# A projection and its rotated twin in adjacent PSUM banks, multiplied by their tables in one VectorE instruction

## The edit

The two products' output buffers become one buffer, with the cosine and the sine product of a step side by side. A step's projection and twin go to banks 0 and 1, or 2 and 3, where they went to banks 0 and 2, or 1 and 3. VectorE multiplies both by their tables in one instruction of 2x260 or 2x320 columns.

```diff
-        qcos = carve3(2, CW)
-        qsin = carve3(2, CW)
+        qrot = carve(4 * CW).rearrange("p (s a n) -> p s a n", s=2, a=2)
+        qcos, qsin = qrot[:, :, 0, :], qrot[:, :, 1, :]
...
-                pe.matmul(ps[:, st % 2, 0:c1 - c0], w_qkv[l][:, col:col + P], hs[:, c0:c1], start=True, stop=True)
-                pe.matmul(ps[:, 2 + st % 2, 0:c1 - c0], w_rot[l][:, col:col + P], hs[:, c0:c1],
+                bank = 2 * (st % 2)
+                pe.matmul(ps[:, bank, 0:c1 - c0], w_qkv[l][:, col:col + P], hs[:, c0:c1], start=True, stop=True)
+                pe.matmul(ps[:, bank + 1, 0:c1 - c0], w_rot[l][:, col:col + P], hs[:, c0:c1],
                           start=True, stop=True).then_inc(s["qk_ps"], 1)
...
-                act.activation(qsq[:, st % SQUARES, 0:width], ps[:, st % 2, 0:width], ACT.Square).then_inc(s["sq_ok"], 1)
+                act.activation(qsq[:, st % SQUARES, 0:width], ps[:, 2 * (st % 2), 0:width], ACT.Square).then_inc(s["sq_ok"], 1)
...
-                dve.tensor_tensor(qcos[:, st % 2, 0:c1 - c0], ps[:, st % 2, 0:c1 - c0], tables[l][:, t, c0:c1], ALU.mult)
-                dve.tensor_tensor(qsin[:, st % 2, 0:c1 - c0], ps[:, 2 + st % 2, 0:c1 - c0], tables[l][:, t + 1, c0:c1],
-                                  ALU.mult).then_inc(s["halves_ok"], 1)
+                dve.tensor_tensor(qrot[:, st % 2, :, 0:c1 - c0], ps[:, 2 * (st % 2):2 * (st % 2) + 2, 0:c1 - c0],
+                                  tables[l][:, t:t + 2, c0:c1], ALU.mult).then_inc(s["halves_ok"], 1)
```

## What the kernel has to compute

```python
def _layer(x, wqkv, qs, ksc, wo, lg, lb, w1, b1, w2, b2):
    h = shift_token(x)
    q, k, v = jnp.split(h @ wqkv, 3, axis=-1)
    q, k, v = (to_heads(q), to_heads(k), to_heads(v))      # 8 heads of 64
    q = l2norm(q) * qs
    k = l2norm(k) * ksc
    # rotary_xpos
    q = q * cos * scale + rotate_half(q) * sin * scale
    k = k * cos / scale + rotate_half(k) * sin / scale
    o = local_attention(q, k, v)                           # windows of 64
    x = x + o @ wo
    ...
```

## Baseline

| | |
|---|---|
| time, median of 3 runs | 522.79 us (521.91 to 522.85) |
| profiled execution, its own time | 522.4 us |
| its span, slowest core | 520.5 us (cores 514.6 to 520.5) |
| PE busy | 408.2 us, 78% |
| VectorE (DVE) busy | 426.8 us, 82%, 789 instructions |
| ScalarE (ACT) busy | 344.2 us, 66% |
| GpSimd (POOL) busy | 344.2 us, 66% |
| granted TensorE clock, mean of each core | 0.950 to 0.954 |

### Profiler output for the unedited kernel

How to read it: one execution, slowest core, us unless ns; L and a number is a source line. 1 busy time by engine, 2 the same in 40 slices (tenths; PEclk the granted TensorE clock), 3 DMA queues, 4 the chain that set the end, 5 groups by cost and what they waited for, 6 DMA issues and landing times. The chain is left out here.

```text
span 520.5 us, 7128 instructions; the slowest of 8 cores (514.6 to 520.5 us)
## 1 busy us (share of the span) xinstructions
PE 408.2 (78%) x2110; PEld 252.4 (48%) x2110; DVE 426.8 (82%) x789; ACT 344.2 (66%) x590; POOL 344.2 (66%) x267
## 2 busy tenths in 40 slices
PE   5989339777777777777777777788997988998986
PEld 3733235444444444444444444446555966556863
DVE  1573989999999999999999999965677856587843
ACT  2105738888888888888888888871456843535831
POOL 1340079999999999999999999961542422352320
PEclk9979657999999999999999999998897999998999
DMA  8600643333333333333333333000630000030000
GB/s 226 172 1 19 236 162 135 127 122 121 122 122 123 122 121 123 122 123 121 122 122 123 123 124 126 31 2 0 223 81 2 1 1 0 3 81 1 1 1 23
DMA packets 15883, 46.97 MB, mean 90 GB/s; under 512 B 2275, under 2 KB 5014, under 8 KB 15462
## 3 DMA queue, kind: packets, MB, share of 16 engines
q1 hardware_dynamic: 15670, 46.20, 26.6%
q0 software_dynamic: 176, 0.33, 0.4%
HBM read 44.11 MB, written 0.57 MB: 86 GB/s over the span
## 5 line engine op out<-in xcount | busy, mean ns | idle before, releaser
L1402 POOL TENSOR_TENSOR arena<-arena 128x836 f32<-128x836 f32 x128 | 252.1, 2019 | 36.6 <-DVE arena L1101 36.6
L1143 DVE TENSOR_TENSOR_SCAN arena<-ps,arena 128x580 f32<-128x580 f32 x128 | 181.9, 1421 | 2.4
L822 ACT ACTIVATE ps<-arena 128x1024 f32<-128x1024 f32 x128 | 143.6, 1122 | 43.4 <-DVE arena L1143 32.3
L535 PE MATMUL ps<-ident,arena 128*128 128x128 f32 x512 | 82.1, 284 | 69.5 <-DVE arena L1143 53.5
L542 PE MATMUL ps<-arena,ident 128*128 128x512 f32 x256 | 132.8, 601 | 0.7 <-ACT arena L832 0.7
L535 PEld LDWEIGHTS ps<-ident,arena 128*128 128x128 f32 x512 | 55.1, 143 | 131.7 <-DVE arena L1143 105.2
L832 ACT ACTIVATE arena<-ps,arena 128x256 f32<-128x256 f32 x256 | 105.4, 463 | 2.0 <-PE ps L535 1.9
L1134 DVE SCALAR_TENSOR_TENSOR arena<-ps,arena 128x444 f32<-128x444 f32 x128 | 76.1, 595 | 0.6 <-DVE arena L1126 0.6
L1453 POOL TENSOR_TENSOR arena<-arena 128x512 f32<-128x512 f32 x18 | 18.7, 1041 | 38.5 <-DVE arena L1270 38.5
L542 PEld LDWEIGHTS ps<-arena,ident 128*128 128x128 f32 x256 | 39.2, 193 | 1.4 <-ACT arena L832 1.4
L549 PEld LDWEIGHTS ps<-arena,ident 128*128 128x128 f32 x128 | 24.4, 190 | 31.4 <-issue 24.0
(11 more groups left out here) (192 smaller groups left out, 570.2 us busy)
## 6 DMA issues: line engine op xcount, KB each, us to landing
arena<-b_rows SPq DMA_DIRECT2D x64, 512.0 KB, 3.7
arena<-c_rows SPq DMA_DIRECT2D x1, 2176.0 KB, 12.6
arena<-arena SPq DMA_DIRECT2D x4, 512.0 KB, 5.6
first_weights<-in_k_tables SPq DMA_DIRECT2D x1, 1280.0 KB
arena<-in_k_tables SPq DMA_DIRECT2D x1, 1280.0 KB
first_weights<-in_ffn_wqkv SPq DMA_DIRECT2D x1, 768.0 KB
arena<-in_ffn_wqkv SPq DMA_DIRECT2D x1, 768.0 KB
xT<-in_x SPq DMA_DIRECT2D x1, 512.0 KB, 5.1
```

What stands on the lines that cost most here:

```text
L535: mm = pe.transpose(bank[:, b * DI + m * P:b * DI + (m + 1) * P], hst[G % STATES][:, m, tokens], ident[:])
L822: act.activation(decay(m), steps[:, m, :], ACT.Exp, scale=A[:, m, G:G + 1]).then_inc(s["da_ok"], 1)
L1143: dve.tensor_tensor_scan(hst[G % STATES][:, m, :], decay(m)[:, WARM:], dBu[G % 3][:, m, WARM:], start[:, G % 2, m:m + 1], ALU.mult, ALU.ad ...
L1402: pool.tensor_tensor(dBu[G % 3][:, m, EARLY:], du[:, m, EARLY:], B_row[G % ROWS_B][:, EARLY:], ALU.mult)\
```

## A guess before measuring

The prediction saw the untouched state loop (60 to 360 us) holding most of the span; in the projection stages 32 x 0.06 = 1.9 us saved, half of it, about 1.0 us, counting, gave 521.8 us, range 520.9 to 522.9.

## Timing with the edit

New time over old: 0.9969, so close to no change.

The changed kernel takes 521.75 us (median of 20 runs) where the kernel before takes 523.0 us, timed beside it; the ratio is 0.9969 with a 95% interval of 0.9959 to 0.998, so 1.6 us faster (1.0 to 2.1). The ratio leaves out the few executions that ran some per cent longer (three of the 20 of the kernel before), and it isn't the quotient of the two medians, which differ by 1.25 us.

What follows compares the result with a forecast made beforehand.

Steps and rivals of the forecast that it cites:

- The product's price: In both projection stages, one long VectorE product was to take about 0.70 us for 520 columns and 0.82 us for 640.
- The saving of a step: In each of 32 projection steps, removing the second start of a VectorE instruction was to save 0.06 us, 1.9 us in all.
- Banks and buffer: In the projection stages, the work of TensorE, ScalarE and GpSimd was to stay the same, only in other banks.
- The share on the path: Of the 1.9 us saved over both projection stages, half was estimated to count, about 1.0 us.
- nothing is gained while TensorE runs projections and values back to back: Around 379 to 384 us, TensorE runs a step's two projections and a value projection back to back; no saving there.
- The strongest other way: In the projection steps, stepping between rows across two banks costs say 0.1 us against 0.06 saved, giving 523.4 us.

## Afterwards

### Why the prediction was right, and what it left out

The forecast was 521.8 us, 1.0 us less than before; measured are 521.75 us, or 1.6 us less (1.0 to 2.1) by the ratio. That the two times agree to 0.05 us is in part luck: the saving was 0.6 us larger than forecast, and the kernel before took 523.0 us beside it and not the 522.79 us of the forecast. The main cause of the outcome is the one it named, the start of a VectorE instruction that goes away 32 times. It gives 1.02 us, 0.51 us in each of the two projection stages. The remaining 0.6 us is not from these stages; the forecast had nothing for it, and part of it goes with TensorE's clock.

- **The product's price.** It was put at 0.70 us for 2x260 columns and 0.82 us for 2x320. Measured: 700 and 822 ns. The slope used, 1.04 ns a column, is a little above that of the rows it was said to come from: 429, 490 and 545 ns at 260, 320 and 376 columns rise by 0.98 to 1.02 ns a column, and the line through the first two ends at 693 and 815 ns. The Trainium skill, page "VectorE: DVE Perf Modes", section on the TRN2 errata, gives (N + 151) / 0.96 ns for an fp32 tensor_tensor add, and says of the fixed latency that a single large tile pays it once and many small tiles pay it each. By that formula I estimate 699 ns for 520 columns and 824 for 640; the trace agrees with both.
- **The saving of a step.** It was put at 0.06 us, from the spacing of the pair. With one product the time from one step's product to the next step's, where VectorE works without a wait, fell from 1.35 to 1.29 us. With each of the two products cut in half, four in all, it was 1.48 us, and the two stages together grew by 2.15 us, so the price holds upwards too.
- **Banks and buffer.** The prediction took their change as free. With two products in the new banks and the new buffer the kernel took 523.28 us against 523.41 us, ratio 1.0 (0.9986 to 1.0014): nothing.
- **The share on the path.** Half of 32 x 0.06 us was taken to reach the end. The stages became 0.51 us shorter each, 1.02 of 1.92 us. The half itself was an estimate that no row gave. The prediction also said that nothing is gained while TensorE runs projections and values back to back. There the projections start 1.93 us apart in both kernels; and counted from the first projection, the changed kernel is 0.26 us ahead at 373 us and at 383 us alike. It is gained in the steps before and after.
- **The strongest other way,** an extra price for the step between the two rows, did not come: 700 and 822 ns are 7 ns above the straight line through the products of one row of 260 and 320 columns, where the forecast's rival had 100 ns.
- **What failed** is a term that the sum did not have. It held everything outside the two stages to be unchanged. Over 20 executions the eight cores' spans were 2.0 us shorter on average than those of the kernel before (1.5 to 2.5), against 1.02 us from the stages, and TensorE's mean granted clock was 0.9572 against 0.9560. In layer 0's attention that clock falls to half for up to 6.8 us, which costs 2.0 us on a core where it comes. From these figures I estimate some 0.4 us for the clock. That fits most of the 0.6 us, but the share is argued and not shown, and the interval of the ratio reaches down to the 1.0 us of the stages.

Why the clock was higher could not be settled. With TensorE's idle time ahead of the fall filled by two unused products of 384 columns, the changed kernel took 520.87 us and, traced once, fell on one core; the kernel before with the same filling took 523.94 us and fell on five, although two cores compared had been as busy to within 0.1 us up to the fall. With the one product in layer 0 alone the kernel took 522.96 us and fell on seven cores; the changed kernel, which runs the same instructions up to there, fell on three. So the count of one traced execution says little of how often a fall comes. With the one product in layer 1 alone the kernel took 523.67 us, ratio 1.0018 (0.9999 to 1.0037); the fall in layer 1's attention had grown from 3.4 to 6.8 us on five cores, and 0.4 us of its time lay outside the instructions' span. That the program reaches the place earlier, the reading tried first, is not shown as the reason. In the traced executions of the kernel before and of the changed one the cores reach their first projection at times 6.0 us apart; whether that decides which of them fall is a guess. The Trainium skill, page "TensorE: Matmul & The Clock Gate", Part 1, says of the warm-up at a kernel's start that the gate's watch on activity isn't reset there, so that the same kernel meets it differently from run to run. Falls on some of eight cores with the same program would agree with that; no run here shows the gate's watch itself.

### What to carry to other kernels

Joining two short VectorE instructions saves one start, here 0.06 us, and nothing of the work on the columns; count the starts, then read from the timeline in which steps VectorE's end is waited for (here half of them). Time a change of a few tenths of a percent stage by stage, on every core: the stages agreed to 0.01 us between kernels where the whole times scattered by 1 us or more. Don't take one traced execution for the rule in what the clock does: read the clock of every execution. And look at TensorE's granted clock in the stages that the change doesn't touch before a gain or a loss is put down to the change.

### What the runs showed of the hardware that was not expected

- TensorE's granted clock fell to half in the middle of a busy stage: each fall in the attention lasted 3.4 or 6.8 us, and one of 6.8 us in layer 0 cost 2.0 us of time. Two cores that had been as busy before it, to within 0.1 us, differed in whether it came. The longest idle time of TensorE in the 25 us ahead of any of these falls was 1.42 us.
- A VectorE product over two PSUM banks, with rows in both of its inputs and its output, takes 700 ns for 2x260 and 822 ns for 2x320, within 7 ns of the straight line through one row of 260 (429 ns) and of 320 (490 ns).
- A saving of 0.5 us in one stage can be lost in the whole kernel: with layer 1's product joined alone, the stage was 0.51 us shorter and the median 0.5 us longer (523.67 against 523.16 us). 0.4 us of this lay outside the instructions' span; inside it the 0.51 us was gone, and the traced execution had a fall of the clock twice as long on five cores.
